# Cross-attention with a mixture of low-rank adapters: the low-rank input of rows 0 to 5 as columns of the base product

### What does this kernel compute?

```python
# x, ctx: (8, 128, 512) f32; 32 query heads, 8 key/value heads of 128
x = x + xattn(layernorm(x), ctx, Wq, bq, Wkv, bkv, Wo, bo)      # softmax attention, 32 x 128 -> 512
x = x + ffn(layernorm(x))

def ffn(x):                                                     # x: (8, 128, 512)
    y = einsum('bth,oh->bto', x, W_base) + b_base               # 512 -> 512
    A, Bm = lora_A[active], lora_B[active]                      # 4 active experts of rank 8
    z = einsum('bth,erh->bter', x, A)                           # low-rank input: 32 columns
    contribs = einsum('bter,eor->bteo', z, Bm) * 2.0            # low-rank output
    logits = (einsum('bth,eh->bte', x, router_W) + router_b)[..., active]   # 4 columns
    alpha = softmax(log(domain_prior[active] + 1e-12) + logits)
    return y + einsum('bteo,bte->bto', contribs, alpha)
```

### Which lines change?

The 36 columns of the low-rank input (32) and the router logits (4) become, for rows 0 to 5, the last columns of the first half of the base product. The base weights are laid out in two column halves, 292 columns with the low-rank columns and 256 without, in one bank of PSUM each; the low-rank weights `az` get a high and a low part too. `lora_in` remains for rows 6 and 7 only. The gates of a row therefore come a slot later, in the slot of its base product: `gate_logits` heads VectorE's queue there, `gate_inputs` follows the maxes. In slots 58 to 62 `turn_za` stands between the attention and `turn_x2`, and `lora_out`, as two products of 256 columns, between heads 1 and 2 of the projection; on VectorE the low part of `za` and the final add follow `ot_low` and stand ahead of `add_y`. On ScalarE the copy of `za` follows `store_ot`. In slot 63 `turn_za` follows the projection. The tiles that hold x, the last output weights and x2 move within `xn_hi` and `xn_lo` to make room.

```diff
@@ -78,10 +78,14 @@
 SUM_X = (1, 6, 7, 4)
 X_GROUP, Y_GROUP = 8, 6
 
-X_BLOCK = {1: 0, 2: 1, 3: 2, 5: 3, 6: 4, 7: 5, 4: 6}
+X_BLOCK = {1: 0, 2: 1, 5: 2, 6: 3, 7: 4, 4: 5, 3: 6}
 RAW_BLOCK = {1: (0, 0), 2: (0, 2), 4: (1, 2)}
 SUM_BLOCK = {5: 0, 6: 1, 7: 2, 3: 3}
 FIRST_SLOT = -B
+
+
+RIDING = B - 2
+HALF_W = HID // 2
 
 
 def x_count(g, pair, prod):
@@ -200,14 +204,17 @@
 
 
         wb_raw = sum_q[:, :, :, :, :].rearrange("p i k c n -> p (i k c n)").rearrange("p (c n) -> p c n", c=C)
-        wb_hi = xn_hi[:, 0:2, :, :].rearrange("p k c n -> p (k c) n")
-        wb_lo = xn_lo[:, 0:2, :, :].rearrange("p k c n -> p (k c) n")
-        x2_hi = [xn_hi[:, 4 + i, 0, :].rearrange("p (c n) -> p c n", c=C) for i in range(2)]
-        x2_lo = [xn_lo[:, 4 + i, 0, :].rearrange("p (c n) -> p c n", c=C) for i in range(2)]
-
-        last_o = [(4, 1), (5, 1), (6, 0), (3, 0)]
+
+
+        wide = HALF_W + JR + E_ACT
+        wa_hi, wa_lo = [xn[:, 0:3, :, :].rearrange("p k c n -> p (k c n)")[:, 0:C * 2 * wide].rearrange(
+            "p (c k n) -> p c k n", c=C, k=2) for xn in (xn_hi, xn_lo)]
+        x2_hi = [xn_hi[:, 3 + i, 0, :].rearrange("p (c n) -> p c n", c=C) for i in range(2)]
+        x2_lo = [xn_lo[:, 3 + i, 0, :].rearrange("p (c n) -> p c n", c=C) for i in range(2)]
+
+        last_o = [(3, 1), (4, 1), (5, 0), (2, 1)]
         last_o_read = [6, 7, 4, 5]
-        b_stack = xn_hi[0:STACK + 2, 6, 1, :]
+        b_stack = xn_hi[0:STACK + 2, 5, 1, :]
         la_raw = raw_q[:, 0, :, :].rearrange("p c n -> p (c n)")
         rw_raw = raw_q[0:E_TOT, 1, :, :].rearrange("p c n -> p (c n)")
         lb_raw = raw_q[:, 2, :, :].rearrange("p c n -> p (c n)")
...
@@ -344,6 +352,19 @@
         def za_ps(b):
 
             return qx_ps[0:STACK, 1, P:2 * P] if b < 4 else score_ps[0:STACK, 0, 0:P]
+
+        def rides(b):
+            return b is not None and b < RIDING
+
+        def base_bank(b):
+
+            if rides(b):
+                return qy_ps[:, :, 0:HALF_W]
+            return score_ps[:, 1, :] if b == RIDING else qy_ps[:, 1, :]
+
+        def low_rank_ps(b):
+
+            return qy_ps[:, 0, HALF_W:wide] if rides(b) else qx_ps[:, 1, 0:JR + E_ACT]
 
         def projects_first(u):
 
...
@@ -666,7 +687,13 @@
 
             def base_low_part(c):
                 pool.wait_ge(wb_hi_done, c + 1)
-                minus(wb_lo[:, c, :], wb_raw[:, c, :], wb_hi[:, c, :].bitcast(F32)).then_inc(wb_lo_done, 1)
+                minus(wa_lo[:, c, :, 0:HALF_W], wb_raw[:, c, :].rearrange("p (k n) -> p k n", k=2),
+                      wa_hi[:, c, :, 0:HALF_W].bitcast(F32)).then_inc(wb_lo_done, 1)
+
+            def az_low():
+                pool.wait_ge(az_hi_done, 1)
+                minus(wa_lo[:, :, 0, HALF_W:wide], az[:, :, :], wa_hi[:, :, 0, HALF_W:wide].bitcast(F32)
+                      ).then_inc(az_lo_done, 1)
 
             def values_low(g):
                 pool.wait_ge(v_hi_done, g + 1)
@@ -693,6 +720,8 @@
                         low_q(n)
                 if u in BO_SLOTS:
                     add_bo(BO_SLOTS.index(u))
+                if u == LAST + 1:
+                    az_low()
                 if turn is not None:
                     x2_low(turn)
                 if u == LAST:
...
@@ -868,7 +897,10 @@
                 act.wait_ge(rows_turned, b + 1)
                 if b:
                     act.wait_ge(x2lo_stored, b)
-                    act.wait_ge(lora_in_done, b)
+                if b > RIDING:
+                    act.wait_ge(lora_in_done, b - RIDING)
+                if b >= 2:
+                    act.wait_ge(ffn_done, b - 1)
                 src = qx_ps[:, 0, :].rearrange("p (c n) -> p c n", c=C)
                 copy(x2_t, src).then_inc(x2t_stored, 1)
                 copy(x2_hi[b % 2], src).then_inc(x2hi_stored, 1)
@@ -880,8 +912,9 @@
 
             def base_high_part(c):
                 act.wait_ge(wb_in, 16)
-                act.wait_ge(q_done, NQ * (G - 1) + ORDER[G - 1].index(("b", 2)) + 1)
-                copy(wb_hi[:, c, :], wb_raw[:, c, :]).then_inc(wb_hi_done, 1)
+                act.wait_ge(q_done, NQ * (G - 1) + ORDER[G - 1].index(("b", 5 if c == C - 1 else 2)) + 1)
+                copy(wa_hi[:, c, :, 0:HALF_W], wb_raw[:, c, :].rearrange("p (k n) -> p k n", k=2)
+                     ).then_inc(wb_hi_done, 1)
 
             def store_zat(b):
                 act.wait_ge(za_turned, b + 1)
@@ -892,6 +925,8 @@
                 g, w = divmod(u, B)
                 if unit(u + 1) and pt_early(u + 1):
                     store_pt(u + 1)
+                if rides(mix):
+                    gate_exp(mix)
                 parts = output_parts(u)
                 if w == 0 or u == -1:
                     for o_group, h in parts[:2]:
@@ -908,7 +943,7 @@
                         high_o(o_group, h)
                 if turn is not None and u >= UNITS:
                     turn_x2(turn)
-                if mix is not None:
+                if mix is not None and u >= UNITS:
                     store_zat(mix)
                 for g_, i in slot_products(u):
                     if ORDER[g_][i][1] in SUM_X:
@@ -919,7 +954,10 @@
                     values_high(VALUE_SLOTS[u])
                 if u == LAST + 1:
                     act.wait_ge(az_done, 2)
-                    copy(az[:, :, :], qx_ps[:, 1, 0:C * (JR + E_ACT)].rearrange("p (c n) -> p c n", c=C)).then_inc(az_stored, 1)
+                    az_ps = qx_ps[:, 1, 0:C * (JR + E_ACT)].rearrange("p (c n) -> p c n", c=C)
+                    copy(az[:, :, :], az_ps).then_inc(az_stored, 1)
+                    act.wait_ge(az_stored, 1)
+                    copy(wa_hi[:, :, 0, HALF_W:wide], az[:, :, :]).then_inc(az_hi_done, 1)
                     turn_x2(turn)
                 if unit(u + 1) and u != -1:
                     store_ot(u + 1)
@@ -928,8 +966,12 @@
                         high_q(NQ * g_ + i + RING)
                 for c in BASE_PARTS.get(u, ()):
                     base_high_part(c)
+                if mix is not None and u < UNITS - 1:
+                    store_zat(mix)
                 if turn is not None and LAST + 1 < u < UNITS:
                     turn_x2(turn)
+                if u == UNITS - 1:
+                    store_zat(mix)
                 if u == LAST - 3:
                     act.wait_ge(base_in, 16)
                     act.wait_ge(q_done, NQ * (G - 1) + ORDER[G - 1].index(("b", 4)) + 1)
@@ -940,7 +982,7 @@
                     copy(b_stack[0:STACK, :], qy_ps[0:STACK, 1, :]).then_inc(bsel_hi, 1)
                 if unit(u + 2) and u != -1 and not pt_early(u + 2):
                     store_pt(u + 2)
-                if turn is not None:
+                if turn is not None and not rides(turn):
                     gate_exp(turn)
 
 
@@ -1121,8 +1163,11 @@
 
             def gate_logits(b):
 
-                dve.wait_ge(lora_in_done, b + 1)
-                nc.vector.tensor_tensor(gates[:, 0, :], qx_ps[:, 1, JR:JR + E_ACT], gate_bias[:, :],
+                if rides(b):
+                    dve.wait_ge(rode, b + 1)
+                else:
+                    dve.wait_ge(lora_in_done, b - RIDING + 1)
+                nc.vector.tensor_tensor(gates[:, 0, :], low_rank_ps(b)[:, JR:JR + E_ACT], gate_bias[:, :],
                                         ALU.add).then_inc(gate_step, 1)
                 dve.wait_ge(gate_step, 5 * b + 1)
                 nc.vector.tensor_reduce(g_max[:, 0:1], gates[:, 0, :], AX_X, ALU.max, negate=True).then_inc(gate_step, 1)
@@ -1135,7 +1180,7 @@
                 nc.vector.tensor_scalar(gates[:, 2, :], gates[:, 1, :], g_inv[:, 0:1], LORA_SCALING, ALU.mult,
                                         ALU.mult).then_inc(gate_step, 1)
                 dve.wait_ge(gate_step, 5 * b + 4)
-                z = qx_ps[:, 1, 0:JR].unsqueeze(1).to_broadcast([P, 3, JR]).rearrange(
+                z = low_rank_ps(b)[:, 0:JR].unsqueeze(1).to_broadcast([P, 3, JR]).rearrange(
                     "p s (e r) -> p s e r", e=E_ACT)
                 alpha = gates[:, 2, :].unsqueeze(1).unsqueeze(3).to_broadcast([P, 3, E_ACT, RANK])
                 nc.vector.tensor_tensor(za[:, :, :, :], z, alpha, ALU.mult).then_inc(gate_step, 1)
@@ -1160,6 +1205,14 @@
                 dve.wait_ge(bsel_hi, 3)
                 minus(b_stack[rows, :], qy_ps[rows, 1, :], b_stack[rows, :].bitcast(F32)).then_inc(bsel_stored, 1)
 
+            def add_ffn(b):
+                dve.wait_ge(ffn_done, b + 1)
+                if rides(b):
+                    row = y[:, b, :].rearrange("p (k n) -> p k n", k=2)
+                else:
+                    row = y[:, b, :]
+                nc.vector.tensor_tensor(row, base_bank(b), row, ALU.add).then_inc(out_added, 1)
+
             def first_stats(u):
 
                 dve.wait_ge(y_added, u + 1)
@@ -1168,6 +1221,8 @@
 
             for u in ALL_SLOTS:
                 turn, mix = ffn_batches(u)
+                if rides(mix):
+                    gate_logits(mix)
```

(121 more changed lines are left out.)

### What did one profiled run look like?

How to read it: one execution, slowest core, us unless ns; L and a number is a source line. 1 busy time by engine, 2 the same in 40 slices (tenths; PEclk the granted TensorE clock), 3 DMA queues, 4 the chain that set the end, 5 groups by cost and what they waited for, 6 DMA issues and landing times.

```text
span 574.5 us, 8936 instructions
## 1 busy us (share of the span) xinstructions
PE 566.9 (99%) x2782; PEld 474.9 (83%) x2782; DVE 369.2 (64%) x655; ACT 328.9 (57%) x981; POOL 288.6 (50%) x296
## 2 busy tenths in 40 slices
PE   8999999999999999999999999999999999999997
PEld 6888888888888888888888888888888888878885
DVE  3773120477776778667776876676777667778654
ACT  5345466475757665566656466657665566654421
POOL 1558597664766483446525562636283413534331
PEclk9999999999999999999999999999999999999999
DMA  8978746346533653554446345543643536332301
GB/s 286 337 203 239 260 125 237 92 156 193 154 115 102 200 147 87 149 154 144 112 131 188 112 112 154 155 120 101 199 141 88 150 86 211 76 91 57 111 37 56
DMA packets 78258, 84.28 MB, mean 147 GB/s; under 512 B 8434, under 2 KB 51442, under 8 KB 77956
## 3 DMA queue, kind: packets, MB, share of 16 engines
q1 hardware_dynamic: 78212, 83.72, 49.4%
HBM read 54.33 MB, written 29.36 MB: 146 GB/s over the span
## 4 chain that ended last, share of the span: by engine, by line
PE 93%; DVE 4%; ACT 1%; DMA 1%; issue 1%; POOL 0%; SPq 0%; DVEq 0%; ACTq 0%
PE out_ps L1314 29%; PE score_ps L1288 9%; PE qx_ps L1226 5%; PE qx_ps L1225 5%; PE qx_ps L1224 5%; PE att_ps L1224 4%; PE att_ps L1226 4%; PE att_ps L1225 4%; PE qy_ps L1226 4%; PE qy_ps L1225 4%; PE qy_ps L1224 4%; PE score_ps L1224 2%; PE score_ps L1225 2%; PE score_ps L1226 2%; PE qy_ps L1387 2%; PE out_ps L1226 1%
## 5 line engine op out<-in xcount | busy, mean ns | idle before, releaser
L808 ACT ACTIVATE prob<-score_ps,neg_max 128x128 f32<-128x128 f32 x256 | 90.7, 366 | 132.0 <-DVE neg_max L1049 132.0
L564 POOL TENSOR_TENSOR wq_lo<-sum_q,wq_hi 128x256 fp32r<-128x256 f32 x64 | 53.3, 839 | 116.1 <-ACT wq_hi L711 116.0
L1314 PE MATMUL out_ps<-wo_hi,ot_hi 128*128 128x512 f32 x224 | 87.6, 391 | 0.0
L1314 PE MATMUL out_ps<-wo_hi,ot_lo 128*128 128x512 f32 x224 | 87.4, 390 | 0.0
L1314 PE MATMUL out_ps<-wo_lo,ot_hi 128*128 128x512 f32 x224 | 87.1, 389 | 0.0
L564 POOL TENSOR_TENSOR wq_lo<-raw_q,wq_hi 128x256 fp32r<-128x256 f32 x48 | 42.9, 902 | 34.8 <-ACT wq_hi L711 34.8
L1075 DVE SCALAR_TENSOR_TENSOR ot_lo<-att_ps,bias_v,ot_hi 128x512 fp32r<-128x512 f32 x64 | 47.0, 734 | 13.0 <-ACT ot_hi L821 11.6
L821 ACT ACTIVATE ot_hi<-att_ps,bias_v 128x512 fp32r<-128x512 f32 x64 | 44.9, 701 | 18.2 <-PE att_ps L1226 17.2
L985 DVE TENSOR_TENSOR pt_lo<-pt_raw,pt_hi 128x512 fp32r<-128x512 f32 x58 | 50.4, 868 | 6.0 <-ACT pt_hi L711 5.6
L1224 PE MATMUL qx_ps<-xn_hi,wq_hi 128*128 128x512 f32 x128 | 53.0, 414 | 0.0
L1084 DVE TENSOR_TENSOR y<-out_ps,y 128x512 f32<-128x512 f32 x64 | 43.4, 678 | 13.6 <-PE out_ps L1314 12.6
(11 more groups left out here) (202 smaller groups left out, 1360.7 us busy)
## 6 DMA issues: line engine op xcount, KB each, us to landing
pt_kept<-turned SPq DMA_DIRECT2D x256, 64.0 KB, 1.8
pt_raw<-pt_kept SPq DMA_DIRECT2D x64, 256.0 KB, 2.7
raw_q<-in_wq SPq DMA_DIRECT2D x32, 256.0 KB, 3.6
raw_o<-in_wo SPq DMA_DIRECT2D x32, 256.0 KB, 3.6
v_kept<-vst SPq DMA_DIRECT2D x16, 256.0 KB, 4.1
k_kept<-kst SPq DMA_DIRECT2D x12, 256.0 KB, 3.4
ctx_raw<-in_ctx_t SPq DMA_DIRECT2D x8, 256.0 KB, 5.6
raw_v<-in_wv SPq DMA_DIRECT2D x8, 256.0 KB, 5.0
```

Source lines behind the costliest of these rows:

```text
L564: return nc.gpsimd.tensor_tensor(dst, a, b, ALU.subtract)
L808: last = nc.scalar.activation(prob[:, h, :], score_ps[:, par, h * P:(h + 1) * P], ACT.Exp, bias=neg_max[:, par, h:h + 1], accum_out=exp_su ...
L1314: ins = nc.tensor.matmul(out_ps[:, :], s[:, par, cols], m, start=(h == 0 and i == 0), stop=(h == H - 1 and i == 2))
```

### What were the times without the change?

| what | value |
|---|---|
| median of 3 runs | 575.81 us (575.35 to 576.96) |
| the profiled execution's own time | 576.6 us |
| its span in the profile | 574.5 us |
| TensorE products (PE) busy | 566.9 us, 99% |
| VectorE (DVE) busy | 369.2 us, 64% |
| ScalarE (ACT) busy | 328.9 us, 57% |
| GpSimd (POOL) busy | 288.6 us, 50% |
| TensorE in the chain that ended last | 93% |
| granted TensorE clock | 9 or more tenths in all 40 slices (mean 1.0) |

### Faster or slower?

Change in run time: +1.4%.

The changed kernel takes 584.13 us (median of 6 runs, 583.11 to 585.56) against 575.66 us (6 runs, 575.35 to 576.96): ratio 1.0144, 95% interval 1.0126 to 1.0161. It is slower by 8.5 us. The profiled execution took 583.16 us, its span is 580.9 us.

A forecast was written before the change was run, and what follows sets the result against it. TensorE was taken to bound the program (566.9 of 574.5 us busy). Net terms of +3.7 us (rows 0 to 2), +1.2 us (rows 3 and 4) and +0.2 us (row 5) gave +5, shaded to +4.2 us: 580.0 us, range 575.6 to 582.5.

The forecast's parts named there:

- TensorE's own work is 0.35 us a row less: Rows 0 to 5 on TensorE: without new waits each slot is 0.35 us shorter, 2.1 us over six rows.
- Low-rank output at 8.4 us behind the y add, wait of 1.6 us, +1.2 us in each of three slots: Rows 0 to 2: TensorE, ready at 6.8 us, waits for za's low part on VectorE; +3.7 us in all.
- VectorE nearly without idle time in these slots: Last slots, where the change acts: VectorE keeps pace with TensorE almost without idle time.
- Rows 3 and 4: gates behind the second norm, wait of 1 us, +0.6 us each: Slots without scores: TensorE waits at the transpose of za for gates behind the second norm; +1.2 us for both.
- Row 5 and the tail: -0.8 us and +1.0 us: Row 5 gains 0.8 us and loses about 1 us as its low-rank output waits for stats; net +0.2 us.
- Sum of +5 us, shaded to +4.2 us for gaps that overlap: Whole program: the net terms of rows 0 to 5 added up, then reduced for overlapping gaps, giving 580.0 us.

### Why the direction was right and the size was not

The forecast was 580.0 us with a range up to 582.5 us; measured were 584.13 us. The main cause of the measured outcome is that the moves made TensorE wait for VectorE's queue, that is, for operations that stand late in VectorE's program order. Some terms first. A slot is one round of the pipeline and ends with one output projection. Slot 58 + b also holds the low-rank work of batch row b. Slots 58 to 60 still hold a softmax as well. `za` is the gated low-rank input, and `ot_lo` the low part of the attention's output. In slots 58 to 60 the low-rank output stands between heads 1 and 2 of the projection and needs za's low part, which stood on VectorE behind the normalising, the transpose and ot_lo. Moving only that low part ahead of the transpose (and the copy of za ahead of that of ot on ScalarE) brought 584.13 down to 579.33 us, 4.8 of the 8.5 us.

- **TensorE's own work is 0.35 us a row less.** Right in kind, and the saving was larger. Products of 292 and 256 columns start 0.13 and 0.12 us apart (estimated 0.14 and 0.13), a row's base product takes 3.03 us (542.20 to 545.23) and not 3.2 us, and the separate product of 0.81 us is gone: about 0.55 us less a row. Slot 63 shrank from 7.39 to 6.66 us, in part because row 4's low-rank output (0.32 us) no longer lies in it.
- **Low-rank output at 8.4 us behind the y add, wait of 1.6 us, +1.2 us in each of three slots.** Near for rows 1 and 2: in slot 59 it started 8.5 us behind the y add (521.77 to 530.32) and the wait was 1.4 us, and the two slots grew by 0.81 and 1.23 us. **This is the step that failed, in its count of three equal slots:** row 0's slot grew by 4.14 us, 2.9 us more than counted (0.3 us of it because row 0's low-rank output now lies in its own slot). Two things were left out. Row 0's base product now spans both banks of qy_ps, and the low-rank output weights are made in the second one, so it waited 2.45 us for their low part. And in this slot VectorE starts late: the y add of slot 57 began 2.6 us behind the last output product (506.68 to 509.25) and not 0.4 us as in slot 60 (541.97 to 542.40), with the weights' low part (0.68 us) still ahead of statistics, second norm and gates. In the kernel before, it was 2.4 us already (507.84 to 510.25). The count from the y add was carried over from a slot in which VectorE is level with TensorE.
- **VectorE nearly without idle time in these slots.** That held less well after the change. The gates moved behind the second norm, and the norm waits 0.7 to 1.1 us in each of slots 58 to 63 for the power that GpSimd computes. In the kernel before, the gates and the final add lay in that gap. So part of what TensorE waited for is VectorE's idle time and not its work.
- **The clock.** Not in the forecast. Behind the 2.45 us wait the granted clock was 0.50, the lower of the two levels (1.2 of 2.4 GHz), and row 0's base product took 4.64 us in place of 3.07 us. All six executions of the changed kernel show a mean clock of 0.994 to 0.997. Not all of the 1.6 us reached the end. The gates of row 0 waited 0.71 us for the slowed product, and where the first column part no longer waited and the clock stayed full, slot 58 was 0.78 us shorter (13.88 against 14.66 us). With za's low part early, the slot took 12.50 us in an execution with full clock and 13.73 us in one of a close variant with the same wait where the clock fell, so the price was 1.2 us there. With ten added products in the wait the clock stayed at 1.00, and the time was 583.20 us, which isn't told apart from 584.13 us; in that trace VectorE was held up by a late load through GpSimd, so it doesn't measure the price. The Trainium skill, "TensorE: Matmul & The Clock Gate", section "What's actually happening", says that a gate lets through fewer clock pulses depending on how busy TensorE has been recently. The traces fit that where the clock was 0.50 behind the wait and 1.00 with the wait filled; in one execution it also stayed at 1.00 behind an unfilled wait of 2.48 us.
- **Rows 3 and 4: gates behind the second norm, wait of 1 us, +0.6 us each.** Right: waits of 0.91 and 0.92 us, slots longer by 0.50 and 0.53 us. With the gates of these two rows ahead of the second norm the waits went, and the time fell from 578.91 to 577.54 us.
- **Row 5 and the tail: -0.8 us and +1.0 us.** Right: -0.73 and +1.08 us. With za's low part ahead of the row statistics the tail's 1.20 us wait went, and the tail shrank from 15.2 to 14.6 us.
- **Sum of +5 us, shaded to +4.2 us for gaps that overlap.** The shading went the wrong way: the waits that were counted came at nearly their full size. The slots add up to +7.56 us, and the 2.9 us that row 0's slot took beyond its count are more than the whole difference from 5 us.

That the wait for row 0 was missed does not mean that it is the cause by itself. With the first column part released from it the wait was gone and the time was 583.99 us, unchanged, because TensorE then waited 1.70 us for the same row's za, made from its gates. With that and the early low part together it was 580.08 us, no better than the early low part alone (579.33 us). Row 0's slot is then held by the gates that moved into it, which on VectorE stand behind the weights' low part, the statistics and the second norm. No run put row 0's separate low-rank product back alone, so that the whole rest of 2 us in slot 58 (12.50 against 10.52 us) would go with it is argued, not shown. Nor did a run move row 0's gates ahead of the second norm, or GpSimd's power ahead of its other work, so what the wait for GpSimd costs in slots 58 to 60 stays open.

### What carries over to other kernels?

When a small product of the leading engine is folded into a larger one, write down when its result is released before and after: here about 0.5 us of TensorE work a row was saved, and the result came a slot later, behind an operation of VectorE that waits for a third engine. Work that is put between two pieces of the leading engine's queue turns from something with slack into something with none, so its inputs have to move ahead in the other engines' queues in the same edit. Count the first and the last turn of such a pipeline by their own rows; the middle ones came within 0.4 us of their count here, the first one was off by 2.9 us. Look also at what an operation filled before it is moved: the gates had lain in VectorE's wait for GpSimd, and putting those of two rows back there took both waits for them away.

### What did the runs show of the hardware?

The granted clock did not follow the length of a wait alone. Behind a 2.48 us wait it stayed at 1.00 in one execution, behind waits of 2.51 and 2.97 us in two others it fell, and in one kernel it fell to 0.50 for over 3 us in the tail, behind a wait of only 1.20 us, with several short waits ahead of it. Removing the long wait did not make the fall impossible: in the traced execution without it, the fall came in the tail, and three of four executions of that kernel still had a mean clock of 0.997. With the wait filled one of four had. What decides between two such executions is left open.
